# The second expert stage of a gated cross-attention block: 32x32 array tiles, d halves outside, slots interleaved in pairs

## The chip, the cores and the metric

One core of a Trainium2 chip runs the whole kernel. The metric is the device time of one execution in microseconds; the median of three runs is compared. The profile is one execution recorded by the hardware profiler, and its "span" goes from the first to the last recorded instruction.

## The reference, cut to what matters

32 sequences of 224 tokens of 512 numbers (T = 7168 tokens, x) first pass a cross-attention, whose output is x2. The second half is a mixture of experts in which the tokens are taken in groups of G = 32 successive ones, N = 224 groups in all. There are 32 x 4 = 128 experts (e, s); in each group each expert picks the one token with the highest logit. Only the lines on the experts stand here:

```
logits = einsum('bntd,des->bntes', grouped, Wc) + bc + tie
perm = (logits == max(logits, axis=-3))                      # 0 or 1: who picks which token
permuted = einsum('bntd,bntes->bnesd', grouped, perm)        # the chosen token of each expert
inner = relu(einsum('bnesd,esdf->bnesf', permuted, W1) + b1) # F = 32 hidden numbers
result_permuted = einsum('bnesf,esdf->bnesd', inner, W2) + b2 # 512 numbers of d again
result = einsum('bnesd,bntes->bntd', result_permuted, perm)  # back to the tokens
out = x2 + tanh(g_ffn) * result
```

So the last stage has, for each group and expert, an answer of 512 numbers (a product over f = 32), and then for each group a product of the 32 x 128 matrix perm with the 128 answers. All is computed in fp32; perm and b2 are fp32r where b2 is split into a high and a low part.

## The kernel before, in words

Three stages follow each other, each behind a barrier of its own (a Block): `attention_and_routing`, `experts_up` and `experts_down`. Each engine has its own program, written out by hand, and they meet at semaphores; the order of the work is the order of these programs. PE is TensorE, DVE VectorE, ACT ScalarE, POOL GpSimd, SP the engine that issues all DMAs.

**Set-up** (`weights`, lines 129 to 304). It loads and splits the attention's weights. Wc is loaded as it lies, experts in the order (e, s), one column of Wc for each partition of the logits (line 174); bc is one small DMA (line 176). ACT and DVE wait for seven small loads (lines 262, 282) before they go on.

**experts_up** (lines 869 to 1109). 8 blocks of 16 experts. PE picks tokens with matmuls against a 0/1 matrix (L1076), ACT and DVE move them to SBUF (L1010, L1012), PE multiplies with W1 (L1096: 4 matmuls of 32 columns each side by side, in four column tiles of the array), ACT adds the bias and relu (L1029), and SP stores the hidden numbers in DRAM as [j, partition, group] (line 967). At its head the choices are turned (L1055) and copied by DVE in the order that the picks need (lines 1040 to 1042, L1042).

**experts_down** (lines 1112 to 1427), the stage of the change. Partition r*32 + f of `hid` and `w2T` holds hidden number f of the experts of row group r; j = 0..31 is the expert in its row group (a slot). `NBLK` = 7 blocks of GB = 32 groups (1024 tokens). For each block:

- POOL (L1282) spreads the hidden numbers: `wide` has for each j a block-diagonal matrix of 128 x 128 (4 row groups x 32 groups), eight instructions a block.
- PE `downs(k, q)` (line 1371, L1385), q = one of four quarters of d: for each of 32 j one matmul, wide (128x128) with w2T (128 columns), fp32, each shown as two records. Four j fill a bank of PSUM; a ring of four banks is used, and PE waits for `staged` before it takes one again.
- ACT (L1304) copies each bank to `stage`, 8 evacuations a quarter. It also casts the choices to fp32r (`permR`, L1311), and b2 and the gate once.
- DVE `turn(k, q)` (L1340) transposes blocks of 32x32 of a whole quarter from `stage` to `answers`, so that the expert becomes the partition. Each instruction has 4096 elements a partition; successive ones lie 128 numbers (512 bytes) apart in `stage` and 256 (1 KB) apart in `answers`.
- PE `sums(k, h)` (line 1389), h = half of d: for each of 8 tiles of 128 tokens, perm times b2 high (L1405) and low (L1406) over the full array, then 4 matmuls of 32 columns (L1408, four column tiles), one per group, with 256 columns of answers. Two tiles share a bank (`sum_bank`), a pair.
- DVE `add(k, h)` (L1348) multiplies the pair by the gate and adds x2, which SP has loaded (L1221), and SP stores it (L1239).

Software pipelining is written into `one(k)` of each engine: on PE downs(k, 0), sums(k-1, 1), downs(k, 1), downs(k, 2), sums(k, 0), downs(k, 3). W2 is loaded once, 32 DMAs of 256 KB (L1208), into the buffer of the answers, and DVE turns it in 8 instructions (L1321) into w2T.

The lines that the prediction names are L1304, L1311, L1321, L1340, L1348, L1385, L1405, L1406, L1408, L1208, L1221 and L1239 here, L1042, L1055, L1076 and L1096 in experts_up, and in the attention three that serve as a price: L472 (POOL adds two tiles of 512), L536 and L659 (ACT and DVE read every fourth number of a row of xn2, in `by_part`), with L567 and L281 (ACT copies and DVE subtracts 512 numbers that lie side by side).

## Time and profile before

| | |
|---|---|
| runs (3) | 1968.37, 1970.94, 1972.98 us; median 1970.94 |
| the profiled execution | span 1970.2 us; the page gives no other time for it |
| busy over the span | PE 1836.2 us (93%), PE's weight loads 1625.4 (82%), DVE 1271.6 (65%), ACT 736.1 (37%), POOL 507.3 (26%) |
| mean granted TensorE clock | 0.966 of full speed |
| DMA | 185.98 MB, mean 94 GB/s |
| last stage | first DMA at 1572.62 us, so 398 us of the span |

How to read it: a busy share is a mean over stages with different limits, so the last stage has to be read by itself. Start times count from the start of the span. A number in square brackets at the end of a row is the time in which the engine stood idle before it, and what ended it. `x8` is the count of instructions that a row merges, and the time in a merged row goes from the first start to the last end. In the groups by line the figures are: total busy us, mean ns of one | idle us before them. In the table of windows they are, after the stretch and its length: busy us of PE, PE's weight loads, DVE, ACT and POOL, each with its instructions, then the granted clock (1.00 is full), the DMA share and GB/s.

### The profile page before, as it was taken

To read this page: it belongs to the slowest core of one execution; us is meant where nothing else is said; L and a number is where in the kernel's file an instruction comes from. 1 tells how busy PE (TensorE), PEld (TensorE's weight loads), DVE (VectorE), ACT (ScalarE), POOL (GpSimd) and SP (SyncE) were. 2 spreads that over 40 slices of the span, in tenths; PEclk is the share of its full clock that TensorE was granted. 3 is DMA by queue.
4 is the path that set the end of the run, shared out by engine and by line. 5 is a ranking of instruction groups with operands and counts; after the bars stand their busy time and mean duration, and the time that the engine had idled before them with its cause. 6 is when DMAs were issued, how large, how long until landed. Compare 5 with 4: busy or idle time off the path is not lost. (4 is left out here: it accounts for less than half of the span.)

```text
span 1970.2 us, 42752 instructions
## 1 busy us (share of the span) xinstructions
PE 1836.2 (93%) x16576; PEld 1625.4 (82%) x16576; DVE 1271.6 (65%) x2088; ACT 736.1 (37%) x1459; POOL 507.3 (26%) x545
## 2 busy tenths in 40 slices
PE   8999999999999999999999999994798858999997
PEld 6889999999999999999999989983677656777775
DVE  4666666666766666676666666743243378777776
ACT  2333433343434343443344333421243422343342
POOL 0242223322332233222422242313143011111110
PEclk9999999999999999999999999996899979999998
DMA  5122322232123222322222122107822292333333
GB/s 187 51 75 94 107 70 68 89 106 79 68 85 105 84 68 81 104 89 68 78 101 96 68 74 96 64 19 205 225 65 65 63 208 68 89 105 94 103 95 116
DMA packets 173460, 185.98 MB, mean 94 GB/s; under 512 B 42656, under 2 KB 137376, under 8 KB 169248
## 3 DMA queue, kind: packets, MB, share of 16 engines
q1 hardware_dynamic: 173376, 184.74, 31.2%
q8 instruction: 68, 1.11, 0.3%
q14 instruction: 16, 0.13, 0.0%
HBM read 135.16 MB, written 49.55 MB: 94 GB/s over the span
## 5 line engine op out<-in xcount | busy, mean ns | idle before, releaser
L479 POOL TENSOR_TENSOR ctxL<-ctx_raw,ctxH 125x512 fp32r<-125x512 f32 x192 | 253.5, 1355 | 36.6 <-ACT ctxH L567 36.6
L1340 DVE STREAM_TRANSPOSE answers<-stage 128x4096 f32<-128x4096 f32 x28 | 230.1, 8329 | 17.7 <-ACT stage L1304 17.6
L1385 PE MATMUL ps_down<-w2T,hidden_wide 128*128 128x128 f32 x1792 | 211.8, 282 | 30.7 <-DVE w2T L1321 21.3
L1385 PEld LDWEIGHTS ps_down<-w2T,hidden_wide 128*128 128x128 f32 x1792 | 208.6, 197 | 36.8 <-DVE w2T L1321 23.9
L727 PE MATMUL ps<-probsTL,ctxH 125*128 125x224 f32 x768 | 216.4, 282 | 0.0
L1304 ACT ACTIVATE stage<-ps_down 128x512 f32<-128x512 f32 x224 | 132.2, 597 | 213.6 <-PE ps_down L1385 199.1
L729 PE MATMUL ps<-probsTH,ctxH 125*128 125x224 f32 x768 | 210.8, 274 | 0.0
L728 PE MATMUL ps<-probsTH,ctxL 125*128 125x224 f32 x768 | 210.1, 274 | 0.0
L495 ACT ACTIVATE probs<-ps,exp_shift 128x750 f32<-128x750 f32 x64 | 56.7, 886 | 403.8 <-DVE exp_shift L600 403.8
L472 POOL TENSOR_TENSOR x<-x,out_bias_row 128x512 f32<-128x512 f32 x64 | 81.2, 1290 | 452.1 <-DMA x<-in_x 444.0
L727 PE MATMUL ps<-ctxTL,atH 128*96 128x376 f32 (+1 forms) x512 | 172.6, 337 | 0.9 <-DVE x L637 0.9
L728 PE MATMUL ps<-ctxTH,atL 128*96 128x376 f32 (+1 forms) x512 | 171.1, 334 | 0.0
L729 PE MATMUL ps<-ctxTH,atH 128*96 128x376 f32 (+1 forms) x512 | 170.8, 334 | 0.0
L1012 DVE TENSOR_SCALAR chosen<-ps_up 128x512 f32<-128x512 f32 x112 | 77.5, 692 | 131.7 <-PE ps_up L1076 131.7
L1076 PEld LDWEIGHTS ps_up<-pick,tok 128*128 128x128 f16 x3584 | 116.5, 102 | 51.0 <-DMA tok<-halves_scratch 30.5
L1076 PE MATMUL ps_up<-pick,tok 128*128 128x64 f16 x3584 | 121.1, 199 | 39.0 <-DMA tok<-halves_scratch 29.2
L516 ACT ACTIVATE ctxTH<-ps 128x375 fp32r<-128x375 f32 x256 | 107.4, 495 | 118.8 <-PE ps L737 118.8
L728 PEld LDWEIGHTS ps<-probsTH,ctxL 125*128 125x128 f32 x768 | 147.7, 192 | 0.0
L727 PEld LDWEIGHTS ps<-probsTL,ctxH 125*128 125x128 f32 x768 | 147.6, 192 | 0.0
L729 PEld LDWEIGHTS ps<-probsTH,ctxH 125*128 125x128 f32 x768 | 147.6, 192 | 0.0
L727 PE MATMUL ps<-xnTL,w_qkH 128*128 128x224 f32 x512 | 144.3, 282 | 1.8 <-DVE xnTL L608 1.8
L729 PE MATMUL ps<-xnTH,w_qkH 128*128 128x224 f32 x512 | 141.1, 276 | 0.0
(140 smaller groups left out, 4150.2 us busy)
## 6 DMA issues: line engine op xcount, KB each, us to landing
ctx_raw<-in_ctx SPq DMA_DIRECT2D x32, 1500.0 KB
x_pairs<-x_scratch SPq DMA_DIRECT2D x56, 256.0 KB, 3.4
out<-x_pairs SPq DMA_DIRECT2D x56, 256.0 KB, 2.5
tok<-halves_scratch SPq DMA_DIRECT2D x3, 3584.0 KB, 28.8
xn<-in_x SPq DMA_DIRECT2D x32, 256.0 KB, 3.2
x<-in_x SPq DMA_DIRECT2D x32, 256.0 KB, 4.3
x_scratch<-x SPq DMA_DIRECT2D x32, 256.0 KB, 2.0
halves_scratch<-token_halves SPq DMA_DIRECT2D x32, 256.0 KB, 2.9
```

What stands on the lines that cost most here:

```text
L472: pool.tensor_tensor(xv, xv, out_bias_row[0:n, :], ALU.add).then_inc(bias_added, 1)
L479: pool.tensor_tensor(ctxL[:, c, :], ctx_raw[1 - par][:, c, :], ctxH[:, c, :].bitcast(F32), ALU.subtract).then_inc(ctx_low, 1)
L495: act.activation(probs[0:n, q, :].rearrange("p (a b) -> p a b", b=KH), score_view(q), ACT.Exp, bias=shift[0:n, q, 1:2], scale=SCALE, accum ...
L516: act.activation(ctxTH[:, n // 2, n % 2 * KH:n % 2 * KH + KH], bank(bk, P, KH), ACT.Copy).then_inc(ctxT_high, 1)
L727: pe.matmul(out, lh, rl, start=first, stop=False)
L728: pe.matmul(out, ll, rh, start=False, stop=False)
L729: return pe.matmul(out, lh, rh, start=False, stop=last)
L1012: eng.tensor_scalar(dst, src, 1.0 / UP, None, ALU.mult).then_inc(moved[1], 1)
L1076: mm = pe.matmul(out, tok[:, tt, t, h, :], rhs, start=(h == 1), stop=(h == 0))
L1304: act.activation(stage[:, q % 2, g * JG:(g + 1) * JG, :], ps[:, g % RING, :].rearrange("p (j d) -> p j d", j=JG), ACT.Copy).then_inc(stage ...
L1340: dve.transpose(answers[:, q // 2, :, at].rearrange("p n d -> p d n"), stage[:, q % 2, :, :].rearrange("p j d -> p d j")).then_inc(turned, 1)
L1385: mm = pe.matmul(ps[:, g % RING, i * QW:(i + 1) * QW], wide[:, j, :, :].rearrange("p r n -> p (r n)"), w2T[:, j, q * QW:(q + 1) * QW], sta ...
```

## The change

The stage `experts_down` is rewritten; some layouts before it follow.

- **Down matmuls in 32x32 tiles.** No block-diagonal `wide`: each matmul takes 32 rows (row group r) of `hid` for 32 groups, and writes 32 partitions (column tile c) and 256 numbers of d. Four slots c with the same r go to the four column tiles, two such sets fill a bank; bank r belongs to row group r. Partition c*32 + n of PSUM then holds group n of the slots c, c+4, ...
- **d halves outside.** The loop goes over 14 units u = (half h, block k), all h = 0 first; a unit has 4 steps m. In a step PE does 4 groups of down matmuls and the sums of one pair of unit u - 2.
- **Interleaved slots.** The answers buffer is [slot pair, d, 2]: ACT reads the two slots of a bank alternately and writes them side by side; DVE transposes in place, two numbers at a time; the sums read every second number. There are three such buffers, one for a unit.
- The hidden numbers are loaded once, whole; W2 is loaded straight into w2T and transposed in place; b2 and the sums are put in the order of d by ACT (`by_d`), the sum is scaled by ACT into `gated`, and POOL adds x2. x2 has three slots. Choices are loaded and cast once a unit.
- Expert order is now (s, e) in Wc, bc, b2 and the choices: POOL reorders Wc in the set-up, bc and b2 come in four DMAs each, and the copy of the choices in experts_up reads another order. Hidden numbers are stored as [partition, j, group].

The diff, cut; of the rewritten function the new text stands, with indentation of one blank a level. `ev(i, per, k)` is `per * i + k + 1`.

```diff
+    wc_raw = wb("wc_raw", [P, DT, ES])
+    wc_made = wsem("wc_in_order")
...
-      sp.dma_start(wc[:, :, :], a["L0_ffn_Wc"].rearrange("(t p) e s -> p t (e s)", p=P)).then_inc(small, 16)
+      sp.dma_start(wc_raw[:, :, :], a["L0_ffn_Wc"].rearrange("(t p) e s -> p t (e s)", p=P)).then_inc(small, 16)
       with nc.allow_non_contiguous_dma(reason="a bias as a column"):
-       sp.dma_start(bc[:, :], a["L0_ffn_bc"].rearrange("e (s o) -> (e s) o", o=1)).then_inc(small, 16)
+       bc_v = a["L0_ffn_bc"].rearrange("e (s o) -> s e o", o=1)
+       for s in range(sh.S):
+        sp.dma_start(bc[s * sh.G:(s + 1) * sh.G, :], bc_v[s]).then_inc(small, 16)
...
+      pool.wait_ge(small, 16 * 10)
+      for t in range(DT):
+       pool.tensor_copy(wc[:, t, :].rearrange("p (s e) -> p s e", s=sh.S),
+           wc_raw[:, t, :].rearrange("p (e s) -> p s e", s=sh.S)).then_inc(wc_made, 1)
+      pool.wait_ge(wc_made, DT)
...
-     sp.dma_start(scratch["hidden"][bass.ds(k * JB, JB)].rearrange("j p n -> p j n"), hidden[par][:, :, :]).then_inc(hidden_out[par], 16)
+     sp.dma_start(scratch["hidden"][:, bass.ds(k * JB, JB), :], hidden[par][:, :, :]).then_inc(hidden_out[par], 16)
...
-     src = ps[:, 4 + t % 4, 0:P // 2].bitcast(F16).rearrange("p (r k j) -> p r k j", r=4, j=JB)
+     src = ps[:, 4 + t % 4, 0:P // 2].bitcast(F16).rearrange("p (j r k) -> p r k j", r=4, j=JB)
...
 def experts_down(nc, sh, a, scratch, out):
+ HW = C // 2
+ MS = NJ // 4
+ STEPS = MS // 2
+ EVACS = 4 * STEPS
+ UNITS = 2 * NBLK
+ RING = 3
+ PAIRS = TB // (2 * P)
+ SLOTS = 3
+ w2_v = a["L0_ffn_W2"].rearrange("(r g) s (h q y t) f -> r h q y (g s) (t f)", r=4, h=2, q=2, t=YT)
...
-  w2T = sb("w2T", [P, NJ, C])
-  answers = sb("answers", [P, 2, GB, HW])
-  w2_raw = answers[:, :, :, :].rearrange("p h n d -> p (h n d)").rearrange("p (q j t f) -> p q j t f", q=4, j=NJ, t=YT)
-  stage = sb("stage", [P, 2, NJ, QW])
-  hid = sb("hid", [P, NJ, GB])
-  wide = sb("hidden_wide", [P, NJ, 4, GB])
+  w2T = sb("w2T", [P, 2, NJ, HW])
+  answers = [sb(f"answers{n}", [P, NJ // 2, HW, 2]) for n in range(RING)]
+  hid = sb("hid", [P, NJ, N])
   choices = sb("choices", [P, TB], F16)
   permR = sb("permR", [P, TB], F32R)
   b2H, b2L = (sb(f"b2{h}", [P, C], F32R) for h in "HL")
-  x2 = sb("x2_pairs", [P, PAIRS, 2, HW])
-  b2 = x2[:, PAIRS - 1, :, :].rearrange("p a d -> p (a d)")
-  pieces = sb("pieces32", [P, 4])
+  gated = sb("gated_sum", [P, 2, HW])
+  x2 = sb("x2_pairs", [P, SLOTS, 2, HW])
...
+  b2 = answers[2][:, 0, :, :].rearrange("p d a -> p (d a)")
...
+  def where(u):
+   return u // NBLK, u % NBLK
+  def pair(u, i):
+   return u * PAIRS + i
+  def by_d(v):
+   return v.rearrange("p (q y t) -> p q t y", t=YT, y=32)
...
    def _(sp):
+    def load_w2(h, half):
+     js = slice(half * NJ // 2, (half + 1) * NJ // 2)
+     for q in range(2):
+      for r in range(4):
+       sp.dma_start(w2T[r * 32:(r + 1) * 32, h, js, q * QW:(q + 1) * QW], w2_v[r, h, q, :, js, :]).then_inc(w2_in[2 * h + half], 16)
+    def load_hidden(half):
+     js = slice(half * NJ // 2, (half + 1) * NJ // 2)
+     sp.dma_start(hid[:, js, :], scratch["hidden"][:, js, :]).then_inc(hid_in[half], 16)
+    def load_choices(u):
+     _, k = where(u)
+     sp.dma_start(choices[:, :], scratch["choices"][:, k * TB:(k + 1) * TB]).then_inc(choices_in, 16)
+    def rows(v, g):
+     h, k = where(g // PAIRS)
+     at = k * TB + g % PAIRS * 2 * P
+     return v[at:at + 2 * P, h * HW:(h + 1) * HW].rearrange("(a p) d -> p a d", a=2)
+    def load_x2(g):
+     if g >= UNITS * PAIRS:
+      return
+     if g >= SLOTS:
+      sp.wait_ge(x2_out[g % SLOTS], 16 * (g // SLOTS))
+     sp.dma_start(x2[:, g % SLOTS, :, :], rows(x2_v, g)).then_inc(x2_in[g % SLOTS], 16)
     load_w2(0, 0)
     load_hidden(0)
     load_w2(0, 1)
+    load_hidden(1)
+    sp.dma_start(g_raw[:, :], a["g_ffn"].rearrange("(o c) -> o c", o=1).broadcast_to([P, 1])).then_inc(g_in, 16)
+    b2_v = a["L0_ffn_b2"].rearrange("g s d -> s g d")
+    for s in range(4):
+     sp.dma_start(b2[s * 32:(s + 1) * 32, :], b2_v[s]).then_inc(b2_in, 16)
     load_choices(0)
+    for g in range(SLOTS):
+     load_x2(g)
+    load_w2(1, 0)
+    load_w2(1, 1)
+    for u in range(UNITS):
+     if u + 1 < UNITS:
+      sp.wait_ge(perm_cast, ev(u, 1))
+      load_choices(u + 1)
      for i in range(PAIRS):
+      g = pair(u, i)
+      sp.wait_ge(added, ev(g, 1))
+      sp.dma_start(rows(out_v, g), x2[:, g % SLOTS, :, :]).then_inc(x2_out[g % SLOTS], 16)
+      if g >= 1:
+       load_x2(g - 1 + SLOTS)
+    for n in range(SLOTS):
+     sp.wait_ge(x2_out[n], 16 * len(range(n, UNITS * PAIRS, SLOTS)))
    def _(pool):
+    for g in range(UNITS * PAIRS):
+     pool.wait_ge(scaled, ev(g, 2, 1))
+     pool.wait_ge(x2_in[g % SLOTS], 16 * (g // SLOTS) + 16)
+     xt = x2[:, g % SLOTS, :, :]
+     pool.tensor_tensor(xt, xt, gated[:, :, :], ALU.add).then_inc(added, 1)
    def _(act):
+    act.wait_ge(b2_in, 64)
+    act.activation(b2H[:, :].rearrange("p (q t y) -> p q t y", q=4, t=YT), by_d(b2), ACT.Copy).then_inc(b2_high, 1)
+    def cast(u):
+     act.wait_ge(choices_in, 16 * ev(u, 1))
+     if u >= 1:
+      act.wait_ge(summed, ev(u - 1, PAIRS, PAIRS - 1))
+     act.activation(permR[:, :], choices[:, :], ACT.Copy).then_inc(perm_cast, 1)
+    def keep(u, m):
+     if m == 0 and u >= RING:
+      act.wait_ge(summed, ev(u - RING, PAIRS, PAIRS - 1))
+     if m == 0 and u == 2:
+      act.wait_ge(b2_low, 1)
+     for r in range(4):
+      act.wait_ge(down, ev(u, EVACS, 4 * m + r))
+      slot = r * MS + 2 * m
+      act.activation(answers[u % RING][:, slot // 2, :, :], ps[:, r, :].rearrange("p (a d) -> p d a", a=2),
+         ACT.Copy).then_inc(staged, 1)
+    def scale_sum(u, i):
+     g = pair(u, i)
+     act.wait_ge(summed, ev(g, 1))
+     if g >= 1:
+      act.wait_ge(added, ev(g - 1, 1))
+     else:
+      act.wait_ge(gate_done, 1)
+     for o in range(2):
+      act.activation(by_d(gated[:, o, :]), sum_bank(i)[:, o, :].rearrange("p (q t y) -> p q t y", q=2, t=YT),
+         ACT.Copy, scale=gate[:, 0:1]).then_inc(scaled, 1)
+    cast(0)
+    for u in range(UNITS + 2):
+     for m in range(STEPS):
+      if u < UNITS:
+       keep(u, m)
+      if u >= 2:
+       scale_sum(u - 2, m)
+     if 2 <= u < UNITS + 1:
+      cast(u - 1)
    def _(dve):
+    def turn_w2(h, m):
+     if m % 2 == 0:
+      dve.wait_ge(w2_in[2 * h + m // 2], 128)
+     v = w2T[:, h, 8 * m:8 * m + 8, :].rearrange("p j (b f) -> p (j b) f", f=32)
+     dve.transpose(v, v).then_inc(w2_turned, 1)
+    for m in range(STEPS):
+     turn_w2(0, m)
     dve.wait_ge(b2_high, 1)
+    dve.tensor_tensor(b2L[:, :].rearrange("p (q t y) -> p q t y", q=4, t=YT), by_d(b2),
+        b2H[:, :].bitcast(F32).rearrange("p (q t y) -> p q t y", q=4, t=YT), ALU.subtract).then_inc(b2_low, 1)
+    for u in range(UNITS):
+     dve.wait_ge(staged, ev(u, EVACS, EVACS - 1))
+     for q in range(2):
+      v = answers[u % RING][:, :, q * QW:(q + 1) * QW, :].rearrange("p n d a -> p d n a")
+      dve.transpose(v, v).then_inc(turned, 1)
+     if u < STEPS:
+      turn_w2(1, u)
    def _(pe):
+    def downs(u, m):
+     h, k = where(u)
+     if k == 0:
+      pe.wait_ge(w2_turned, 4 * h + m + 1)
+      if h == 0 and m % 2 == 0:
+       pe.wait_ge(hid_in[m // 2], 16)
+     for r in range(4):
+      n = 4 * m + r
+      if u > 0 or m > 0:
+       pe.wait_ge(staged, ev(u, EVACS, n - 4))
+      rows = slice(r * F, (r + 1) * F)
+      for o in range(2):
+       for c in range(4):
+        j = 4 * (2 * m + o) + c
+        mm = pe.matmul(ps[c * 32:(c + 1) * 32, r, o * HW:(o + 1) * HW], hid[rows, j, k * GB:(k + 1) * GB],
+           w2T[rows, h, j, :], start=True, stop=True, tile_position=(r * F, c * 32))
       mm.then_inc(down, 1)
+    def sums(u, i):
+     h, _ = where(u)
+     if i == 0:
+      pe.wait_ge(turned, ev(u, 2, 1))
+      pe.wait_ge(perm_cast, ev(u, 1))
+      if u == 0:
        pe.wait_ge(b2_low, 1)
+     if u > 0:
+      pe.wait_ge(scaled, ev(pair(u - 1, i), 2, 1))
      at = slice(h * HW, (h + 1) * HW)
+     tiles = [(sum_bank(i)[:, o, :], permR[:, (2 * i + o) * P:(2 * i + o + 1) * P]) for o in range(2)]
+     for o, (acc, who) in enumerate(tiles):
+      pe.matmul(acc, who, b2H[:, at], start=(o == 0), stop=False, skip_group_check=True)
+      pe.matmul(acc, who, b2L[:, at], start=False, stop=False, skip_group_check=True)
+     for o, (acc, who) in enumerate(tiles):
+      for g in range(P // G):
+       mm = pe.matmul(acc[g * G:(g + 1) * G, :], who[:, g * G:(g + 1) * G].bitcast(F32),
+          answers[u % RING][:, (2 * i + o) * 2 + g // 2, :, g % 2], start=False, stop=True, skip_group_check=True)
+     mm.then_inc(summed, 1)
+    for u in range(UNITS + 2):
+     for m in range(STEPS):
+      if u < UNITS:
+       downs(u, m)
+      if u >= 2:
+       sums(u - 2, m)
...
-  "hidden": nc.dram_tensor("hidden_scratch", [sh.ES // 4, P, sh.N], F32, kind="Internal").ap(),
+  "hidden": nc.dram_tensor("hidden_scratch", [P, sh.ES // 4, sh.N], F32, kind="Internal").ap(),
```

## Rows read from the trace of the kernel before

**Rows 1.** The page's first line: the span

```profile
span 1970.2 us, 42752 instructions
```

**Rows 2.** timeline, start of the last stage: start us, us, engine, line, instruction

```profile
1572.62 1.95 SPq L1208 DMA_DIRECT2D answers<-in_L_ffn_W  x4
...
1580.12 3.80 DVE L1321 STREAM_TRANSPOSE w2T<-answers 128x2048 f32<-128x2048 f32 x1 [14.94 <-DMA answers<-in_L_ffn_W]
...
1583.98 6.13 PE L1385 MATMUL ps_down<-w2T,hidden_wide 128*128 128x128 f32 x32 [16.36 <-DVE w2T L1321]
...
1589.66 2.04 ACT L1304 ACTIVATE stage<-ps_down 128x512 f32<-128x512 f32 x4
...
1584.26 29.63 SPq L1208 DMA_DIRECT2D answers<-in_L_ffn_W  x24
```

**Rows 3.** windows, four successive halves of blocks: the first, and the sum of four

```profile
1736.53:1760.89 24.36, 22.55 (x208) 18.01 (x208) 19.25 (x7) 9.56 (x16) 8.03 (x8) 1.00 0.28 88
...
sum 99.37, PE 91.69 PEld 72.52 DVE 76.96 ACT 39.67 POOL 16.05; mean PE 22.92 PEld 18.13 DVE 19.24 ACT 9.92 POOL 4.01
```

**Rows 4.** chain of waits, one half of a block: start us, us, what

```profile
1744.60 7.36 PE ps_down L1385 x64
...
1752.61 8.15 DVE answers L1340
```

**Rows 5.** groups by line and shape, whole span, DVE, ACT and POOL

```profile
L1340 DVE STREAM_TRANSPOSE answers<-stage 128x4096 f32<-128x4096 f32 x28 | 230.1, 8329 | 17.7 <-ACT stage L1304 17.6
...
L1304 ACT ACTIVATE stage<-ps_down 128x512 f32<-128x512 f32 x224 | 132.2, 597 | 213.6 <-PE ps_down L1385 199.1 <-DVE answers L1340 14.3
...
L1311 ACT ACTIVATE permR<-choices 128x1024 fp32r<-128x1024 f16 x7 | 7.3, 1050 | 0.0
...
L472 POOL TENSOR_TENSOR x<-x,out_bias_row 128x512 f32<-128x512 f32 x32 | 41.8, 1307 | 452.1 <-DMA x<-in_x 444.0 <-POOLq L161 8.1
```

**Rows 6.** timeline of PE, up matmuls in four column tiles

```profile
1549.32 1.72 PE L1096 MATMUL ps_up<-chosen,w 128*32 128x224 f32 x32
...
1564.39 3.23 PE L1096 MATMUL ps_up<-chosen,w 128*32 128x224 f32 x64
```

**Rows 7.** timeline of PE, one tile of the sums and the next one's start

```profile
1736.54 0.38 PE L1405 MATMUL ps_down<-b2H,permR 128*128 128x256 f32 x1 [1.99 <-DVE answers L1340]
...
1736.75 0.28 PE L1406 MATMUL ps_down<-b2L,permR 128*128 128x256 f32 x1
...
1736.96 0.64 PE L1408 MATMUL ps_down<-answers,permR 128*32 128x256 f32 x8
...
1737.53 0.38 PE L1405 MATMUL ps_down<-b2H,permR 128*128 128x256 f32 x1
```

**Rows 8.** groups by line and shape, whole span: with and without a stride

```profile
L536 ACT ACTIVATE token_halves<-xn 128x512 f16<-128x512 f32 x32 | 36.3, 1134 | 10.3 <-DVE xn L649 10.3
...
L567 ACT ACTIVATE ctxH<-ctx_raw 125x512 fp32r<-125x512 f32 x192 | 103.2, 621 | 0.0
...
L659 DVE SCALAR_TENSOR_TENSOR token_halves<-xn,token_halves 128x512 f16<-128x512 f32 x32 | 34.4, 1076 | 10.6 <-ACT token_halves L536 10.6
...
L281 DVE TENSOR_TENSOR Wq_L<-raw_Wq,Wq_H 128x512 fp32r<-128x512 f32 x4 | 2.8, 692 | 6.4 <-ACT Wq_H L258 6.3
...
L1321 DVE STREAM_TRANSPOSE w2T<-answers 128x2048 f32<-128x2048 f32 x8 | 30.9, 3898 | 25.4 <-DMA answers<-in_L_ffn_W 25.4
```

**Rows 9.** timeline, the last row of the span

```profile
1966.83 0.75 DVE L1348 SCALAR_TENSOR_TENSOR x_pairs<-ps_down,gate,x_pairs 128x512 f32<-128x512 f32 x1 [1.55 <-DMA x_pairs<-x_scratch]
```

**Rows 10.** timeline, set-up and head of experts_up

```profile
18.43 0.20 ACT L263 ACTIVATE gate<-g_raw 128x1 f32<-128x1 f32 x1 [0.68 <-DMA bc<-in_L_ffn_bc]
...
20.48 0.39 PE L210 MATMUL ps_weights<-Wk_H,Wq_H 128*128 128x512 f32 x1
...
1347.48 8.52 DVE L1042 COPY perm<-ps_up 128x128 f16<-128x128 f16 x56 [1.88 <-PE ps_up L1055]
...
1379.09 5.66 PE L1076 MATMUL ps_up<-pick,tok 128*128 128x64 f16 x112 [16.35 <-DMA tok<-halves_scratch]
```

More of the change, by code:

```diff
@@ L1250, in one @@
-                def one(k):
-                    here, before = parts(k)
-                    if before:
-                        pairs(k - 1, 1)
-                    if here and not (known(k) and k + 1 >= NBLK):
-                        sp.wait_ge(wide_made, ev(k, FQ, FQ - 1))
-                        load_hidden(k + 1)
-                        sp.wait_ge(perm_cast, ev(k, 1))
-                        load_choices(k + 1)
-                    if here:
-                        pairs(k, 0)
-                blocks(sp, one)
@@ L1313, in _ @@
-                blocks(act, one)
+                act.wait_ge(b2_in, 64)
[15 more added lines that the diff above has]
+                                       ACT.Copy).then_inc(staged, 1)
```

200 lines of the change are left out of this document (10 added, 190 removed).

## The prediction

> **What bounds the kernel now.** The change rewrites the last stage (`experts_down`) and touches two places before it, so I first cut the span into stages, then read the steady part of the last one. That stage runs from its first load at 1572.62 us to the end of the span at 1970.2 us [rows 1, 2]: 398 us for 7 blocks, each worked in two halves of d. In the steady part a half takes 99.37 / 4 = 24.84 us; PE is busy for 22.9 of them, DVE for 19.2, ACT for 9.9, at a granted clock of 1.00, that is 2.4 GHz, in the first [rows 3]. The chain of waits shows why PE isn't the only limit: down matmuls for 7.36 us, one evacuation, a DVE transpose of 8.15 us, then sums [rows 4]. PE work is the bound, and DVE is close behind with 28 transposes of 8.33 us [rows 5].
>
> **What the work of a half becomes.** I call 32 groups x one half of d a unit; there are 14, each of 4 steps. A step has 4 groups of down matmuls (8 matmuls each, K=32, M=32, 256 columns), 4 evacuations by ACT, and one pair of sums of the unit before the last, its scaling by ACT and its adding by POOL.
>
> *Down matmuls.* Before: 64 matmuls of 128x128x128 per half, 32 of them in 7.36 us [rows 4], 14.7 us. After: 128 small ones of twice the columns, 0.43 us each if alone. Column tiles do run side by side here: the up matmuls (M=32, 224 columns) take 3.23 - 1.72 = 1.51 us for 32 records more [rows 6], 4 records per 0.189 us, so a round of four tiles of 256 columns takes 0.189 x 256/224 = 0.216 us. A group is four rounds (two records a matmul, two sets of four). Whether the next group, which is in the next 32 rows of the array, starts while this one's last round runs, no row shows: the bounds are 3 rounds, 0.65 us, and 4 rounds, 0.86 us. I take 0.65: the tiles and the bank that it needs are free. By the Trainium skill (TensorE: Matmul & The Clock Gate, Part 3: Packing small matmuls) row and column tiles compose, 10.6 times for 16 tiles; no run shows the row part yet.
>
> *Sums.* Before, a tile takes 1.00 us: 0.21 for each bias matmul, 0.57 for eight records, which are two rounds with entry and drain [rows 7]. After, a pair has its four bias matmuls first (0.84), then four rounds without a break: 0.57 + 2 x 0.216. That is 1.84 us instead of 2.00. The moving operand is now read with a stride of 8 bytes, which no row has: bounds nothing and doubled rounds, 0.86 us a pair. I take nothing, as in the rows of the same matmul without a stride.
>
> *Step.* 4 x 0.65 + 0.22 (the last round) + 0.14 (0.57 less two rounds, the drain before other tiles) + 1.84 = 4.80 us, so 19.2 us a unit against 24.84.
>
> *ACT.* Back to back an evacuation takes 2.04 / 4 = 0.51 us [rows 2]. From 512 to 1024 elements the price rises from 597 to 1050 ns [rows 5], 0.88 ns each, so a scaling of 256 takes 0.4 us. A unit has 16 x 0.51 + 8 x 0.4 + 1.05 (cast) = 12.4 us, hidden under 19.2. But the evacuation now reads PSUM alternately from two places 1 KB apart, and the scaling writes 16 bytes apart. Upper bound, by the row that reads SBUF 16 bytes apart: 1134 ns against 621 in a row [rows 8], 0.51 us more per 512 elements. Lower bound: nothing. I take nothing, since the rows that pay read SBUF; the doubt is rival (a).
>
> *DVE.* Its adds go; 28 transposes of 4096 elements stay, now over pairs of neighbours. Bounds: 8.33 us as now, and 4.3 us at 1.05 ns an element (512 in 692 ns with the start-up [rows 8]). All rows with 16 bytes or more between elements cost 1.7 to 2.0 ns each (L659, L536, L1321, L1340 [rows 5, 8]), so I take 4.3, and 2.1 for w2's eight of 3.90. The Trainium skill (Advanced Engine Details and Errata, Memory Cachelines) says that SBUF wants two hits on each line of 16 bytes; a pair gives two. DVE then needs 8.7 us a unit, or 16.7 at the old rate: under 19.2 both times.
>
> *POOL and DMA.* POOL loses the wide hidden and gets 4 adds a unit of 1.3 us (as L472 [rows 5]), 5.2 beside 19.2. Its waits (scaled, x2 landed) hold up only its own adds and, a pair later, ACT's scaling. Loads of x2 are issued two pairs, 9 us, ahead. Choices are loaded 14 times, not 7: 256 KB each, beside PE.
>
> **The start gets longer.** The w2 loads flow at 24 x 256 KB in 29.63 us, 212 GB/s, and 1 MB lands 7.5 us after its first issue, 2.6 more than its flow [rows 2]. ACT now casts the choices ahead of its first evacuation, and SP issues them behind 4.2 MB of w2, 3.7 MB of hidden and 0.3 MB of b2: with hidden at 212 GB/s all has landed at 1615, with hidden for nothing but its half at 1607. I take 1611, and 1612 after the cast. PE does one step early, stops at four full banks, and goes on then: 16 x 0.65 = 10.4 us, plus 3 because its first 16 matmuls after idle time took 6.13 us, not 3.7 [rows 2]. Unit 0 ends at 1626.
>
> **Sum.** Unit 1 without sums 10.8, to 1637; 12 units x 19.2, to 1867; the sums of unit 12, 7.4, cover the transposes of unit 13 (8.7 from 1865); its sums 7.4, to 1882; tail: two scalings, add, and store (0.8 + 1.3 + 2.6, the last as from the last add to the end of the span [rows 9]), 1887. At the old rate DVE stalls the early units by about 5 us and the end by 8.
>
> *Before the stage.* Three more DMAs of bc at 0.66 us, for which ACT already waits (its table row starts at 18.43, released by bc [rows 10]): 2 us later, of which PE, with work of its own until 20.5, sees 0 to 2; I take 1. The new wait of POOL holds only its four reordering copies of 128 elements, at most 1 us each, beside DVE's last lows of that block: 0 to 2 us, I take 0. The copies into perm read with a stride: 56 in 8.52 us, at most 6 us more, covered by the 16.35 us in which PE waits for tokens [rows 10]. Hidden is stored in longer runs: nothing. So 1888 in the span. The profiled span, 1970.2, lies 0.7 below the median of three runs, 1970.94, and the page gives no other time of that execution: 1889, rounded 1890.
>
> **Rivals.** (a) *ACT becomes the bound.* The strided read from PSUM costs what that from SBUF does: 1.02 us an evacuation, a unit 16.4 + 3.2 + 1.05 = 20.6, with the scaling's writes as dear 22.7. Units 0 and 1 end at 1631 and 1649; 12 x 21.6 to 1908, then 8.7 + 7.4 + 6: 1930, between 1918 and 1943. For it: every other strided row pays. Against it: none reads PSUM. The Trainium skill (same page, PSUM Cachelines) wants each two elements in PSUM side by side, for the sake of matmuls; if it holds for ACT it is this rival. (b) *PE's step is longer.* Row groups wait for each other: 0.86 us a group, 5.44 a step, 1643 + 261 + 21 = 1925. Or the 8-byte stride halves the moving stream: 5.66 a step, 1637 + 271 + 28 = 1936. (c) *Slower: the 32x32 tiles don't run side by side.* Its place is the down group; it decides when a group passes (24.84 - 4 x 1.98) / 16 = 1.06 us. With two at a time a group is 1.73 us, a unit 35.6: about 2119. With none, 3.46 us: about 2500. For it: no row has a row tile. Against it: rows 6, with four column tiles at once. (d) *It comes to nothing:* both halves of (b) make 25.2 us a unit, 1643 + 302 + 28 = 1973.
>
> **Chances.** Forecast, with DVE at either rate (1880 to 1902), 0.42; (b) 0.22; (a) 0.18; (d) 0.06; (c) 0.12. Faster by over 0.2%, about what a measurement of this kernel can tell, 0.82; same 0.06; slower 0.12. The range leaves out (c) and (d). Low, 1872: all has landed at 1607, row groups overlap by more than a round, and the set-up adds nothing. High, 1958: (a) or (b) at its dear end with DVE at its old rate.
>
> **What would show it.** Right: groups of down matmuls 0.65 us apart, 1.84 us a pair of sums, evacuations of 0.60 us with a gap before them, transposes of 4.3 us, the first evacuation near 1612, units of 19 us with PE over 90% busy. Wrong: evacuations near 1.1 us, PE idle in each step (a); groups at 0.86 us or rounds of the sums at 0.43 (b); groups over 1.06 (c); a granted clock of 0.5 inside the units, or PE waiting for transposes or x2, which no step of mine has.

## The result, and the profile after

The changed kernel takes 1850.36 us (median of 4 runs, 1846.38 to 1855.88) against 1970.09 us of the kernel before beside it: ratio 0.9393, 95% interval 0.9374 to 0.9411. The direction was right, the size was not: 120 us gained where 80 were forecast, and the time lies below the range. The profiled execution has a span of 1844.7 us. The forecast's sum gave 1888 for it, so 43 us have to be found. (One of the four runs of f4_start below, 1879.50 us, fell in a slower state of the chip with a lower granted clock and is left out of that kernel's time and ratio.)

First the steady part: the windows of four successive units, from one unit's first transpose to the next one's (length; then busy time of PE, weight loads, DVE, ACT and POOL; granted clock; DMA share; GB/s).

```profile
1687.86:1703.56 15.70, 15.60 (x343) 9.64 (x336) 8.78 (x3) 13.35 (x25) 5.17 (x4) 1.00 0.50 152
...
sum 62.69, PE 62.35 PEld 38.57 DVE 35.10 ACT 53.28 POOL 20.65; mean PE 15.59 PEld 9.64 DVE 8.77 ACT 13.32 POOL 5.16
```

Beside [rows 3] the unit went from 24.84 to 15.67 us, and the roles from "PE, with DVE close behind" to PE alone: it is busy 15.59 of 15.67 us, at a clock of 1.00. DVE fell from 19.2 to 8.8. ACT rose from 9.9 to 13.3, which makes it next in line. The timeline of one step shows what fills PE.

```profile
1727.74 2.25 PE L1336 MATMUL ps_down<-w2T,hid 32*32 32x256 f32 x64
1727.88 1.22 ACT L1285 ACTIVATE gated_sum<-ps_down,gate 128x256 f32<-128x256 f32 x2 [0.77 <-PE ps_down L1356]
1728.89 2.09 ACT L1274 ACTIVATE answers<-ps_down 128x512 f32<-128x512 f32 x4
...
1729.92 0.39 PE L1352 MATMUL ps_down<-b2H,permR 128*128 128x256 f32 x1
1730.14 0.28 PE L1353 MATMUL ps_down<-b2L,permR 128*128 128x256 f32 x1
...
1730.59 1.11 PE L1356 MATMUL ps_down<-answers,permR 128*32 128x256 f32 x16
1731.63 2.25 PE L1336 MATMUL ps_down<-w2T,hid 32*32 32x256 f32 x64
```

Read by starts, since each matmul overlaps the next: four groups of down matmuls with their drain take 1729.92 - 1727.74 = 2.18 us (forecast 2.6 + 0.22 + 0.14 = 2.96), the pair of sums 1731.63 - 1729.92 = 1.71 (forecast 1.84), the step 3.89 (forecast 4.80). The groups by line give the other prices.

```profile
L1316 DVE STREAM_TRANSPOSE answers<-answers 128x4096 f32<-128x4096 f32 x28 | 122.8, 4425 | 87.4 <-ACT answers L1274 87.4
L1274 ACT ACTIVATE answers<-ps_down 128x512 f32<-128x512 f32 x224 | 118.9, 612 | 3.5 <-PE ps_down L1336 1.5
L1250 POOL TENSOR_TENSOR x_pairs<-x_pairs,gated_sum 128x512 f32<-128x512 f32 x56 | 72.1, 1288 | 251.7 <-ACT gated_sum L1285 248.6 <-DMA x_pairs<-x_scratch 3.1
L1305 DVE STREAM_TRANSPOSE w2T<-w2T 128x2048 f32<-128x2048 f32 x8 | 18.1, 2280 | 31.1 <-DMA w2T<-in_L_ffn_W 31.1
```

A transpose of 4096 elements takes 4.43 us instead of 8.33 [rows 5], the one for w2 2.28 instead of 3.90 [rows 8]. Four evacuations in a row take 2.09 us, as before the change [rows 2], though they now read PSUM alternately from two places.

The start and the end of the last stage, from the timeline:

```profile
1566.50 5.80 SPq L1195 DMA_DIRECT2D w2T<-in_L_ffn_W  x8
...
1602.81 2.04 ACT L1274 ACTIVATE answers<-ps_down 128x512 f32<-128x512 f32 x4
1603.53 22.85 PE L1336 MATMUL ps_down<-w2T,hid 32*32 32x256 f32 x512 [16.07 <-ACT answers L1274]
...
1613.62 8.77 DVE L1316 STREAM_TRANSPOSE answers<-answers 128x4096 f32<-128x4096 f32 x2 [10.56 <-ACT answers L1274]
1624.50 8.73 DVE L1316 STREAM_TRANSPOSE answers<-answers 128x4096 f32<-128x4096 f32 x2
...
1813.22 8.78 DVE L1316 STREAM_TRANSPOSE answers<-answers 128x4096 f32<-128x4096 f32 x2 [6.89 <-ACT answers L1274]
...
1827.04 1.07 ACT L1263 ACTIVATE permR<-choices 128x1024 fp32r<-128x1024 f16 x1
...
1828.20 0.55 PE L1352 MATMUL ps_down<-b2H,permR 128*128 128x256 f32 x1 [5.20 <-issue]
...
1831.33 1.19 ACT L1285 ACTIVATE gated_sum<-ps_down,gate 128x256 f32<-128x256 f32 x2 [3.22 <-PE ps_down L1356]
...
1833.98 1.19 ACT L1285 ACTIVATE gated_sum<-ps_down,gate 128x256 f32<-128x256 f32 x2 [1.47 <-POOL x_pairs L1250]
...
1840.72 1.26 POOL L1250 TENSOR_TENSOR x_pairs<-x_pairs,gated_sum 128x512 f32<-128x512 f32 x1 [1.35 <-ACT gated_sum L1285]
```

A unit's first transpose marks that its last bank was evacuated. With these marks the 43 us fall into place:

| stretch | forecast, us | measured, us | difference |
|---|---|---|---|
| to the first load of the stage | 1573.6 | 1566.5 | -7.1 |
| first load to first evacuation | 38.4 | 36.3 | -2.1 |
| to the end of unit 0 | 14.0 | 10.8 | -3.2 |
| unit 1 | 11 | 10.9 | 0 |
| 12 units | 230.4 | 188.7 | -41.7 |
| last unit through to the end of the span | 21 | 31.5 | +10.5 |

The miss is the steady unit; a longer end hides a quarter of it.

The zero of unit 1 is luck, as its window shows (columns as above; the clock is the third figure from the end).

```profile
1613.62:1624.50 10.88, 10.88 (x276) 10.18 (x267) 10.88 (x3) 9.60 (x17) 0.00 (x0) 0.50 0.92 171
```

PE was busy all the time, but the granted clock was 0.50, that is 1.2 GHz, as in all work of this stage before it. It reached 1.00 only in unit 2, after the first sums had begun at 1626.31 us; the mean of unit 2 was 0.82. I had priced 16 groups of down matmuls at the full clock and with little overlap; what ran were 16 groups of 0.68 us at half the clock and with much overlap. The two errors cancel. Unit 0 ran at 0.50 too, and there I had made a slip: I charged 16 groups after the first evacuation, although PE had done four of them before it, 2.6 us too many.

The experiments take the terms one by one. Each ratio is to the kernel before, run on the same chip beside it; that of the changed kernel is 0.9393.

### The profile page after: what moved, and what is told of

It is laid out like the page before. It is cut to its first block and busy times, and to the rows that moved or that the text cites. A ratio compares the mean times of both kernels' runs of the same rounds, so it can differ in the third digit from the quotient of the medians.

```text
span 1844.7 us, 45802 instructions
## 1 busy us (share of the span) xinstructions
PE 1731.8 (94%) x18368; PEld 1505.4 (82%) x18368; DVE 1115.9 (60%) x2032; ACT 789.2 (43%) x1578; POOL 525.0 (28%) x546
## 5 line engine op out<-in xcount | busy, mean ns | idle before, releaser
L1316 DVE STREAM_TRANSPOSE answers<-answers 128x4096 f32<-128x4096 f32 x28 | 122.8, 4425 | 87.4 <-ACT answers L1274 87.4
L1336 PE MATMUL ps_down<-w2T,hid 32*32 32x256 f32 x3584 | 133.0, 421 | 37.9 <-DVE w2T L1305 21.9
L1336 PEld LDWEIGHTS ps_down<-w2T,hid 32*32 32x32 f32 x3584 | 90.2, 111 | 78.3 <-issue 35.5
L1250 POOL TENSOR_TENSOR x_pairs<-x_pairs,gated_sum 128x512 f32<-128x512 f32 x56 | 72.1, 1288 | 251.7 <-ACT gated_sum L1285 248.6
```

Of the source, the lines that this page charges most:

```text
L1250: pool.tensor_tensor(xt, xt, gated[:, :, :], ALU.add).then_inc(added, 1)
L1316: dve.transpose(v, v).then_inc(turned, 1)
L1336: mm = pe.matmul(ps[c * 32:(c + 1) * 32, r, o * HW:(o + 1) * HW], hid[rows, j, k * GB:(k + 1) * GB], w2T[rows, h, j, :], start=True, stop= ...
```

## The experiments

**The row groups.** My step "3 rounds or 4" for a group held that the next group can at best start under the last round of this one. Two kernels change the order of the down matmuls.

f1_same_rows: the four groups of a step in the same 32 rows. They still go to four banks, and ACT writes each bank to the slots that it then belongs to (not shown).

```diff
-                    for r in range(4):
-                        n = 4 * m + r
+                    r = m
+                    for m in range(4):
+                        n = 4 * r + m
...
-                                mm = pe.matmul(ps[c * 32:(c + 1) * 32, r, o * HW:(o + 1) * HW], ...
+                                mm = pe.matmul(ps[c * 32:(c + 1) * 32, m, o * HW:(o + 1) * HW], ...
```

> The 16 groups of down matmuls of a unit in another order: the four groups of a step now lie in the same 32 rows of the array (and in four banks), where in the changed kernel each lies in other rows. Theory A (groups in different rows stream at the same time, groups in the same rows wait for each other): four rounds of 0.216 us a group, 0.86 instead of 0.51, so 224 groups x 0.35 = 78 us longer, 1928 us, a step near 5.3 us. Rival B (the tiles are queued one by one, and the rows don't matter): a group stays at 0.51 us, the time within 3 us of 1850.

Measured: 2058.67 us, ratio 1.0437 (1.0402 to 1.0473), 208 us more than the changed kernel and slower than before. ACT now waits for each group, so its evacuations show the groups' distance; the timeline of ACT in two places:

```profile
1654.69 0.60 ACT L1274 ACTIVATE answers<-ps_down 128x512 f32<-128x512 f32 x1 [0.27 <-PE ps_down L1337]
1655.55 0.60 ACT L1274 ACTIVATE answers<-ps_down 128x512 f32<-128x512 f32 x1 [0.27 <-PE ps_down L1337]
...
1739.94 0.60 ACT L1274 ACTIVATE answers<-ps_down 128x512 f32<-128x512 f32 x1 [1.11 <-PE ps_down L1337]
1741.65 0.60 ACT L1274 ACTIVATE answers<-ps_down 128x512 f32<-128x512 f32 x1 [1.11 <-PE ps_down L1337]
```

and its windows, two of 40 us each in the middle of the stage:

```profile
1680.00:1720.00 40.00, 40.00 (x372) 17.86 (x368) 12.57 (x4) 16.53 (x29) 6.35 (x5) 0.54 0.23 61
1720.00:1760.00 40.00, 40.00 (x340) 17.64 (x336) 8.77 (x2) 15.06 (x26) 5.07 (x4) 0.50 0.21 61
```

The first two are 0.86 us apart, theory A to the digit: in the same rows a group has its four rounds to itself. The clock was 1.00 there, by a window of its own:

```profile
1653.40:1654.69 1.29, 1.29 (x32) 0.69 (x28) 1.29 (x2) 0.92 (x3) 0.90 (x1) 1.00 0.00 0
```

The others are 1.71 us apart at half the clock: 0.54 and 0.50 of full speed in the two long windows, that is 1.2 GHz, while PE counts as busy all the time. Over the stage the clock rose and fell several times, and the units from unit 2 on took between 25.7 and 40.0 us. I had given the order a price, 78 us, and had not thought of the clock. An estimate: at the full clock a step would be 3.46 + 0.14 + 1.71 = 5.31 us and twelve units 255 us; they took 387.6, so some 133 of the 208 us go with the clock. So overlap of groups in different rows is what makes 0.51 us a group (2.18 us less the drain of 0.14, over four). Why the clock fell was not tested: in unit 1 of the changed kernel it was 0.50 as well, with groups in different rows, PE just as busy and no sums in between.

f2_all_tiles: the 32 matmuls of a step round by round over all 16 tiles. PE now waits for all four banks before the first of them.

```diff
-                    for r in range(4):
...
-                        for o in range(2):
+                    for o in range(2):
+                        for r in range(4):
```

> The 32 down matmuls of a step issued round by round over all 16 tiles of the array, instead of one group of rows after the other. Theory A (all four groups of rows can stream at once; in the changed kernel the order lets only about two): the 64 records of a step pass in 0.9 to 1.2 us instead of 2.0, a step takes 2.8 to 3.0 us, and ACT with 16 x 0.51 + 8 x 0.62 + 1.07 = 14.2 us a unit becomes the bound: 12 units x 1.4 = 17 us less, 1833 us. Rival B (no more than two groups of rows stream at once, whatever the order): a step stays at 3.9 us, the time at 1850.

Measured: 1853.41 us, ratio 0.9413 (0.9388 to 0.9437), no gain. But the timeline of a step shows that the tiles themselves did what A says:

```profile
1741.30 1.48 PE L1336 MATMUL ps_down<-w2T,hid 32*32 32x256 f32 x64 [0.32 <-ACT answers L1274]
1742.63 2.06 ACT L1274 ACTIVATE answers<-ps_down 128x512 f32<-128x512 f32 x4 [0.32 <-PE ps_down L1336]
1742.72 0.39 PE L1353 MATMUL ps_down<-b2H,permR 128*128 128x256 f32 x1
...
1744.84 0.51 PE L1336 MATMUL ps_down<-w2T,hid 32*32 32x256 f32 x16 [0.34 <-ACT answers L1274]
```

**A staggered order.** g1_skew lets two or three groups of rows overlap but fills the first bank early.

```diff
-                    for r in range(4):
+                    for o, r in ((0, 0), (0, 1), (1, 0), (0, 2), (1, 1), (0, 3), (1, 2), (1, 3)):
+                        if o == 0 and (u > 0 or m > 0):
+                            pe.wait_ge(staged, ev(u, EVACS, 4 * m + r - 4))
```

> The down matmuls of a step in a staggered order: sets (o, r) in the order 00 01 10 02 11 03 12 13, so that two or three groups of rows stream at once, but the first bank is full after three sets and ACT needn't wait for the whole step. Theory A (f2_all_tiles lost its gain in the loop between PE and ACT, as all four banks became full together: downs 1.48, four evacuations 2.06, 3.54 us a step): the downs take 1.6 us, the loop opens, and ACT alone, 14.2 us a unit, is the bound: 12 x 1.4 = 17 us less, 1833 us. Rival B (ACT's own order, evacuations and scalings in turn with waits for both, is the loop): 15 us a unit, 1842 us or more. Rival C (two groups of rows at a time are all that helps): 1850.

Measured: 1833.37 us, ratio 0.9312 (0.9296 to 0.9328): 17 us less than the changed kernel. The timeline:

```profile
1723.55 1.82 PE L1334 MATMUL ps_down<-w2T,hid 32*32 32x256 f32 x64
...
1725.30 0.38 PE L1351 MATMUL ps_down<-b2H,permR 128*128 128x256 f32 x1
```

The total is A's, its reason only half. The downs take 1.75 us, not 1.6, and PE is busy for 115.34 of 120 us, so PE holds the unit of 14.4 us and not ACT (111.30 of 120). Four steps of 3.46 us, downs and sums, are 13.84 of it; the rest is one stop of PE in each unit, 0.52 us before the first bias matmul, which the profile puts down to issue. i2_best below shows what it waited for.

g2_skew_share gives the scaling and adding of pairs 0 and 2 of a unit to DVE.

```diff
+                        for q in range(2):
+                            dve.scalar_tensor_tensor(xt[:, q], acc[:, q], gate[:, 0:1], xt[:, q], ALU.mult, ALU.add).then_inc(read, 1)
```

> As g1_skew, and DVE takes the scaling and adding of two of the four pairs of a unit (four instructions of 128 elements each, between its transposes), ACT and POOL the other two. Theory A (ACT is the next bound behind PE): ACT has 16 x 0.51 + 4 x 0.62 + 1.07 = 11.7 us a unit, DVE 8.8 + 8 x 0.4 = 12, PE 4 x (1.6 + 0.05 + 1.71) = 13.4: PE is the bound again, 12 x 2.2 = 26 us less than the changed kernel, 1824 us. Rival B (the stall lies in PE's supply of instructions, which f2_all_tiles showed as idle time by issue): 15 us a unit, 1842.

Measured: 1831.76 us, ratio 0.9304 (0.9288 to 0.9320), the same as g1_skew within the intervals. ACT fell to 94.88 us of 120, and the unit stayed at 14.4. Theory A's "ACT is the next bound" falls: relieving it gains nothing. Rival B's stalls by issue were 5.7 us in 160, too few for 15 us a unit. I had summed 13.4 us for PE. The downs, 1.75 for 1.6 and 0.05, make 0.4 of the missing 1.0, and the stop once a unit makes 0.5 (5.7 us in 160): small as it is, it was the larger part.

**The interleaving.** f3_slots_apart undoes it alone, in ACT's write, in the transpose and in the sums' read.

```diff
-        answers = [sb(f"answers{n}", [P, NJ // 2, HW, 2]) for n in range(RING)]
+        answers = [sb(f"answers{n}", [P, NJ, HW]) for n in range(RING)]
...
-                        v = answers[u % RING][:, :, q * QW:(q + 1) * QW, :].rearrange("p n d a -> p d n a")
+                        v = answers[u % RING][:, :, q * QW:(q + 1) * QW].rearrange("p n d -> p d n")
```

> The interleaving alone undone: the answers buffer is [slot, d], ACT reads PSUM and writes SBUF in a row, the DVE transpose reads 1 KB apart, and the sums read in a row. Theory A (the pairs halve the transposes and cost PE nothing): a transpose takes 8.33 us again, DVE has 16.7 us a unit against PE's 15.6 and becomes the bound, 12 x 1.1 = 13 us, and 8 more at the start and end where nothing covers it: about 1871 us; sums of a pair stay at 1.71 us, an evacuation at 0.51. Rival B (the stride of 8 bytes costs PE time after all): tiles of the sums get shorter than 1.04 us for 16 records, and part of the loss comes back.

Measured: 1876.51 us, ratio 0.9562 (0.9501 to 0.9623): 26 us more. Timeline of DVE, and the window of 60 us in the middle of the stage:

```profile
1650.88 16.98 DVE L1316 STREAM_TRANSPOSE answers<-answers 128x4096 f32<-128x4096 f32 x2
1667.27 2.73 DVE L1305 STREAM_TRANSPOSE w2T<-w2T 128x2048 f32<-128x2048 f32 x1
1669.45 16.95 DVE L1316 STREAM_TRANSPOSE answers<-answers 128x4096 f32<-128x4096 f32 x2
```

```profile
1700.00:1760.00 60.00, 56.03 (x1202) 34.55 (x1193) 60.00 (x8) 47.84 (x89) 18.13 (x14) 0.97 0.50 144
```

DVE is busy without a break and is the bound, 18.6 us a unit while w2's transposes share it and 16.4 after that. The sums' 16 tile matmuls start 1.00 us before the next group instead of 1.04, so the stride of 8 bytes costs PE 0.04 us a pair, 2 us in all; four evacuations take 2.08 to 2.11 us either way. Keeping pairs side by side pays in the transpose and nowhere else. The Trainium skill (Advanced Engine Details and Errata, Memory Cachelines) wants two hits on each line of 16 bytes in SBUF; 8.5 us for a transpose here against 4.4 with pairs agrees. Its rule that in PSUM every two elements should lie side by side (PSUM Cachelines, same page) is given for matmuls, and ACT's alternate read shows nothing of it.

**The order of the sums.** h1_bias_by_tile puts each tile's bias matmuls before its own tiles again.

```diff
                         pe.matmul(acc, who, b2L[:, at], start=False, stop=False, skip_group_check=True)
-                    for o, (acc, who) in enumerate(tiles):
```

> The order of the sums undone: each tile's two bias matmuls stand before its own eight column-tile matmuls again, instead of all four before all sixteen. Theory A (four bias matmuls in a row are 0.12 us apart where the switch between kinds of tiles costs the rest): a pair takes 2 x 1.00 = 2.00 us, as in the kernel before, instead of 1.71: 56 x 0.29 = 16 us more, 1866 us. Rival B (the pair's time is that of its streams, whatever the order): 1850.

Measured: 1872.52 us, ratio 0.9519 (0.9483 to 0.9555), 22 us more. The timeline of one pair:

```profile
1721.04 0.36 PE L1352 MATMUL ps_down<-b2H,permR 128*128 128x256 f32 x1
...
1721.44 0.66 PE L1355 MATMUL ps_down<-answers,permR 128*32 128x256 f32 x8
1722.03 0.39 PE L1352 MATMUL ps_down<-b2H,permR 128*128 128x256 f32 x1
...
1723.05 2.25 PE L1336 MATMUL ps_down<-w2T,hid 32*32 32x256 f32 x64
```

A pair takes 2.01 us: A. Steady units are 17.0 us long instead of 15.67, 1.3 us more where four times 0.30 are 1.2: 16 us in twelve, as forecast. Unit 2 took 20.3 us instead of 16.3, at a mean clock of 0.68 instead of 0.82; why the clock rose later is open. So this edit, the least visible of the change, costs nearly as much as undoing the interleaving.

**The scaling's writes.** h2_scale_in_a_row lets ACT write the scaled sums in a row. It leaves out that d is put back in its own order, so it shows a price and nothing more.

```diff
-                        act.activation(by_d(gated[:, o, :]), sum_bank(i)[:, o, :].rearrange("p (q t y) -> p q t y", q=2, t=YT),
-                                       ACT.Copy, scale=gate[:, 0:1]).then_inc(scaled, 1)
+                        act.activation(gated[:, o, :], sum_bank(i)[:, o, :], ACT.Copy, scale=gate[:, 0:1]).then_inc(scaled, 1)
```

> ACT's scaling writes its 256 elements in a row instead of 16 bytes apart; d stays in the order in which the down matmuls left it, so that this step of the reference (d in its own order) is left out. Theory A (the writes 16 bytes apart are what makes a scaling 0.62 us and a pair of them 1.24 us): 0.4 us each, a pair 0.8 us. Rival B (a scaling has a fixed cost that I read too low): 0.6 us each. The time of the kernel stays at 1850 in both, as ACT is not the bound.

Measured: 1848.76 us (one run); the two scalings of a pair:

```profile
1719.61 0.84 ACT L1285 ACTIVATE gated_sum<-ps_down,gate 128x256 f32<-128x256 f32 x2 [0.82 <-PE ps_down L1355]
```

0.84 against 1.22 us: A. Writes 16 bytes apart cost 0.19 us per 256 elements; reads from PSUM 1 KB apart in turn cost nothing that shows (2.09 us for four evacuations in the changed kernel, 2.08 to 2.11 in f3_slots_apart, which reads in a row). As ACT had room, the time stayed within the spread of the changed kernel.

**The start.** f4_start lets ACT evacuate unit 0 before the casts of b2 and of the choices.

```diff
-                cast(0)
                 for u in range(UNITS + 2):
+                    if u == 1:
+                        act.wait_ge(b2_in, 64)
...
+                        cast(0)
```

> ACT evacuates the first unit before it waits for b2 and the choices (their casts come after that unit, and DVE's subtraction for b2 after its transposes). Theory A (at the start PE only waits for banks that ACT leaves full while it waits for the choices): first evacuation near 1585 us instead of 1603, unit 0 through at about 1601 instead of 1613 since w2 and hidden have landed by then, 10 to 13 us less, 1838 to 1840. Rival B (the start is bound by the loads of hidden and of w2 anyway): 0 to 3 us less.

Measured: 1850.02 us (3 runs), ratio 0.9391 (0.9364 to 0.9417): nothing, as rival B has it. I had left ACT's first wait, that for the gate's load, which stands in SP's queue behind the same megabytes: the first evacuation came 33.4 us after the first load, not 18.

f5_start2 moves that wait too, and puts the casts between evacuations of unit 1.

```diff
-                act.wait_ge(g_in, 16)
-                act.activation(gate[:, :], g_raw[:, :], ACT.Tanh).then_inc(gate_done, 1)
...
+                        if (u, m) == (1, 1):
+                            cast(0)
+                        if (u, m) == (1, 2):
+                            act.wait_ge(g_in, 16)
```

> As f4_start, but ACT waits for nothing before its first unit: the gate's tanh, for which it waited in f4_start too (its load stands behind all of w2 and hidden in the queue), b2's and the choices' casts come between the evacuations of the second unit, DVE's subtraction before that unit's transposes. Theory A (the stop of PE in the first unit is ACT's wait for loads at the end of the queue): first evacuation 20 us after the stage's first load instead of 36, PE's second step right behind it, the third and fourth when the second halves of w2 and hidden have landed, some 31 us after it; unit 0 through at 38 to 40 us instead of 47, the time 7 to 9 us less, about 1842. Rival B (the early units run at the low clock as long as before, and the low clock takes the gain back): 0 to 3 us less.

Measured: 1843.89 us, ratio 0.9377 (0.9350 to 0.9403), 6.5 us less by the medians, though the intervals overlap. The timeline carries it:

```profile
1568.44 5.69 SPq L1195 DMA_DIRECT2D w2T<-in_L_ffn_W  x8
...
1586.90 1.67 ACT L1270 ACTIVATE answers<-ps_down 128x512 f32<-128x512 f32 x3 [21.81 <-PE ps_down L1340]
...
1601.81 21.11 PE L1340 MATMUL ps_down<-w2T,hid 32*32 32x256 f32 x448 [10.20 <-DVE w2T L1308]
```

First evacuation 18.5 us after the first load instead of 36.3; then PE waits for w2's second half. Unit 0 is through 40.7 us after the first load instead of 47.1; unit 1, with the casts among its evacuations, takes 11.9 us instead of 10.9.

g3_all joins this start to g2_skew_share.

> g2_skew_share with the start of f5_start2. If both gains stand, they add: 26 + 8 us less than the changed kernel, 1816 us. If the early part's low clock takes the start's gain back, as g2_skew_share.

Measured: 1827.02 us, ratio 0.9277 (0.9258 to 0.9296), 4.7 us under g2_skew_share by the medians, with intervals that overlap a little, and 11 us above the 1816 expected, of which 8 were missing in g2_skew_share already. The traces show that the start's gain stands beside the other: unit 0 is through 39.8 us after the first load instead of 46.9, and unit 1 takes 1 us more. h3_three_rows changes its order of sets.

```diff
-                    for o, r in ((0, 0), (0, 1), (1, 0), (0, 2), (1, 1), (0, 3), (1, 2), (1, 3)):
+                    for o, r in ((0, 0), (0, 1), (0, 2), (1, 0), (0, 3), (1, 1), (1, 2), (1, 3)):
```

> g3_all with its sets of down matmuls in the order 00 01 02 10 03 11 12 13, three groups of rows in flight instead of two to three. Theory A (the downs' 1.75 us of a step are the bound, and more rows at once shorten them towards the 1.42 of f2_all_tiles): 0.1 to 0.2 us a step less, 5 to 10 us less than g3_all, about 1819. Rival B (the first bank fills later, so ACT's evacuations hold up the next step, or the stream of 64 weight loads is the limit): no change, 1827.

Measured: 1824.32 us, ratio 0.9266 (0.9250 to 0.9281); not to be told from g3_all by the intervals. In its trace the downs take 1.65 us a step where g3_all has 1.75, and a steady unit 14.1 us where it has 14.4: theory A's lower end, 3.5 us in twelve units.

**The end.** i1_tail moves one call of ACT in the changed kernel.

```diff
+                        if m == STEPS - 1 and 2 <= u < UNITS + 1:
+                            cast(u - 1)
                         if u >= 2:
                             scale_sum(u - 2, m)
-                    if 2 <= u < UNITS + 1:
-                        cast(u - 1)
```

> In the changed kernel alone, ACT casts the next unit's choices before it scales the last pair of a unit, not behind it. Theory A (at the end PE's sums of the last unit wait 5.2 us for that cast, which stands behind scalings that each wait for POOL's adding of the pair before, 2.65 us a pair): PE's idle time before the last sums falls from 5.2 to 2.6 us and the chain of scaling and adding runs on without a break: 2.6 us less, 1848, and 28 us from the last unit's first transpose to the end of the span instead of 31.5. Rival B (the stop has another cause, for instance PE's supply of instructions, to which the trace puts it down as issue): 31.5 us as before.

Measured: 1844.96 us (6 runs), ratio 0.9386 (0.9357 to 0.9415). The timeline at the end:

```profile
1813.99 8.78 DVE L1316 STREAM_TRANSPOSE answers<-answers 128x4096 f32<-128x4096 f32 x2 [6.77 <-ACT answers L1274]
...
1824.79 1.07 ACT L1263 ACTIVATE permR<-choices 128x1024 fp32r<-128x1024 f16 x1
...
1825.95 0.36 PE L1352 MATMUL ps_down<-b2H,permR 128*128 128x256 f32 x1 [3.11 <-issue]
```

PE's stop is 3.1 us instead of 5.2, and from the last unit's first transpose to the end of the span it is 1842.9 - 1814.0 = 28.9 us instead of 31.5: theory A in the trace. "issue" there was a wait for the cast, which the profile could not name. The units also got 0.12 us shorter. In the changed kernel the first sums of a unit start 2.33 us after their downs where the others start after 2.18; here all start after 2.18, 0.15 us less once a unit. By the ratios alone the two kernels can't be told apart.

> The same edit in h3_three_rows. There DVE takes half of the pairs, so ACT's queue is shorter and PE waits 2.2 us for the cast: theory A gives 1 us less, 1823; rival B no change, 1824.

The same edit in h3_three_rows gave 1817.50 us (5 runs), ratio 0.9230 (0.9215 to 0.9246), clear of h3_three_rows: 7 us where I expected 1. It is the fastest version here, 33 us below the changed kernel. By the starts of its transposes a steady unit takes 13.73 us instead of 14.11. The timeline of h3_three_rows shows the stop that goes, and the window of i2_best that none is left:

```profile
1722.63 1.09 ACT L1259 ACTIVATE permR<-choices 128x1024 fp32r<-128x1024 f16 x1
...
1723.82 0.36 PE L1373 MATMUL ps_down<-b2H,permR 128*128 128x256 f32 x1 [0.62 <-issue]
```

```profile
1720.00:1780.00 60.00, 60.00 (x1450) 33.32 (x1448) 52.09 (x46) 49.85 (x94) 11.68 (x9) 1.00 0.57 172
```

Once a unit the first bias matmul stood still until the cast was done at 1723.72 us. With the cast earlier, PE is busy for 60.00 of 60 us (57.18 in the same window of h3_three_rows). Between the two profiles lie 6.0 us: 5.2 from unit 0's first transpose to the last unit's, 0.9 behind it.

## Why the prediction was wrong, step by step

- *Down matmuls: the term that failed.* "The bounds are 3 rounds, 0.65 us, and 4 rounds, 0.86 us." The upper one is exact for groups in the same rows (f1_same_rows, 0.86). The lower one was no bound: I let one round of a group hide under the next and called that the best case, though no row excluded more. Four groups took 2.18 us, 0.51 each without the drain, where one after another they need 3.46, and in another order 1.42. Downs of 2.18 instead of 2.96 us, in 48 steps, are 37 of the 42 us that the units came out short. The range's low end claimed to hold "more than a round" of overlap and did not price it.
- *Sums.* 1.71 instead of 1.84 us: four bias matmuls in a row are ready for the tiles after 0.67 us, not 0.84. That is 48 x 0.13 = 6 us. With the downs it makes 44; the sums that wait for the cast once a unit and the low clock at the head of unit 2 take back 2. I had read 0.21 for each from rows where one of the two stands before tiles of another kind. The stride of 8 bytes costs 0.04 us a pair; "nothing" was right.
- *Rival (a), ACT by the PSUM read:* fell. 0.51 us an evacuation, as the forecast took. The scaling was under-priced, 0.62 for 0.4, and was hidden. *Rivals (b), (c), (d):* the tiles run side by side and the stream isn't halved. (b)'s 0.86 exists, one order of loops away.
- *DVE:* 4.43 us for 4.3, 2.28 for 2.1: right. Undoing the pairs made DVE the bound, as it then had 16.4 us a unit, and 18.6 with w2's part, against PE's 15.7. With PE at my 19.2 it would not have been. The pairs matter because PE got faster than I thought.
- *POOL:* 1.29 us an add, hidden in the units: right. *At the end, wrong:* one gated_sum buffer makes scaling and adding take turns, 2.65 us a pair, and the cast of the last choices queues behind them. I had named ACT's wait for POOL and given it no place; my tail of 21 us was 31.5.
- *The start:* unit 0 through 47.1 us after the first load, forecast 52.4. Which wait held it was right, the last loads in SP's queue (f5_start2); 2.6 us of the forecast were my slip in unit 0.
- *Before the stage:* I forecast 1 us later; the stage began 6 us earlier. In the thirteen other profiles that share this code it began between 1566.8 and 1573.0, so a single trace on each side can't show the difference. Not settled.
- *The clock.* The forecast took it as full, but for 3 us at the head of unit 0. It was 1.00 in the steady units, but 0.50 in units 0 and 1 and 0.82 in unit 2. "A granted clock of 0.5 inside the units" stood among my own signs of being wrong; it came, and unit 1's right number hid it. f1_same_rows shows what a low clock costs when it stays.

## What to carry to other kernels

A bound has to be the far end of what the hardware could do, not the first step beyond what a row shows: "the next group overlaps by one round" was a guess that stood as a limit, and the largest term hung on it. In arrays of small tiles the order of the loops is a first-rate choice: let neighbouring matmuls lie in different rows, but stagger the banks so that the engine that empties them can begin early. Price the last unit by its own chain; what is hidden in the steady part comes out there.
